# A gated graph network with routed experts: expert weights prepared earlier, the gated step in another order, the product of gate and state on VectorE

## The chip, the cores and the metric

The kernel runs on one core of a Trainium2 chip. The metric is the device time of one execution in microseconds; lower is better. Engines are called TensorE (PE, matrix products and transposes), VectorE (DVE), ScalarE (ACT), GpSimd (POOL) and SyncE (SP, which here only issues transfers).

## What is computed

Four residual blocks on 8192 tokens of 128 features (128 graphs of 64 nodes): a gated graph network, a mixture of experts, a relational graph network and a second mixture of experts. The change touches the first two.

```python
def _L0_gnn_ref(x, adj, weight, w_ih, w_hh, b_ih, b_hh):   # gru_cell: r, z, n gates
    A = (adj != 0).astype(x.dtype)
    h = x
    for i in range(3):
        m = jnp.einsum('bnd,de->bne', h, weight[i])
        aggr = jnp.einsum('bst,bsd->btd', A, m)
        h = _gru_cell(aggr, h, w_ih, w_hh, b_ih, b_hh)   # n = tanh(i_n + r*h_n); (1-z)*n + z*h
    return h
...
x = x + _L0_gnn_ref(_layernorm(x), adj, ...)
x = x + _L0_ffn_ref(_layernorm(x), ...)     # top 2 of 8 experts, relu, 128 -> 512 -> 128
x = x + _L1_gnn_ref(_layernorm(x), ...)     # relational, mask adj == r
x = x + _L1_ffn_ref(_layernorm(x), ...)     # layer norm, top 2 of 8 experts, gelu
```

## The kernel before

Values that need more than half precision are held as two half-precision parts, a high one and a low one; a "pass" is three matmuls of 128x512 (lines 349 to 351) that multiply such pairs. The high part is an eviction by ScalarE, the low part a subtraction by VectorE.

The kernel is a row of phases, each ended by a barrier of all engines: setup; `first_norm` (layer norm of all tokens, 16 groups of 4 tiles); `gated_graph`; `experts` "1"; `relational`; `experts` "2" and the last combination. Each engine has its own instruction stream, and semaphores order them.

`gated_graph` works in 4 quads of 4 groups (512 tokens each). A quad has 12 steps, three layers of four groups; so there are 48 steps, m = 0 to 47. Step m aggregates group p of layer l over its neighbours (`aggregate`), and does the gates for the group of the step before (n = m - 1) and the state for the one before that (n = m - 2). The bodies named `step` of each engine write this order out by hand. Four PSUM banks hold the gates: BR (reset), BZ (update), BH (hidden part of the new gate) and BN (its input part). Before the change TensorE does the hidden parts of all three (`h_parts`), then the aggregate, then `agg_parts` for BR, BN and BZ. ScalarE evicts the aggregate (`agg_high`, line 905), then takes reset (909), new (922), update and its complement counter (914, 917) and the high half of the new state (`h_his`, 926). VectorE does the low half of the aggregate (1005), `inner` (1010 and 1014), the new gate times counter, called fresh here (in `state`, 1019), the sum with the kept part (1023), and `h_los` (1027). The product of update gate and old state is GpSimd's (line 1167), which waits for the update gate and thereby is paced by the steps.

A quad's first layer starts from rows that first norm wrote. SP transposes them by DMA into the state (`begin`, line 749), and GpSimd adds the two halves into H (1162). While a quad runs, the quad before it is routed (`router`): its result is added to X (`end`), normalised (`stats`, GpSimd's root at 373, `norms`, high, low), transposed by DMA on SP (`turn`, 756), multiplied into scores, and ranked; then GpSimd sends the rows of the quad to their experts' slots in DRAM, one indirect transfer per 128 rows (line 561), three a step.

Behind the loop the last quad is routed alone. Then a weight section loads the weights of both mixtures, 2 MB each: W1 and W2 of the first are split into halves (975, 1120), transposed on TensorE (885) and put into SBUF (983); those of the second are scaled and split in four parts and kept in DRAM (`kept`, 991, 1120, 776). The routing's scratch lies in W2's place until then. MASK, which held adjacency != 0, is rewritten as adjacency == 1 for the relational phase (1111).

`experts` goes over 39 blocks of 512 rows. At its start SP loads three blocks and their tags (1238, 1244), and GpSimd makes the last quad's 32 sends; ScalarE evicts the first half of a block (1344).

## Time and profile before

| | us |
|---|---|
| median of three runs | 1659.37 (1648.53 to 1675.69) |
| the profiled execution | 1655.05 |
| its span, first to last instruction | 1653.2 |
| first norm | 36.0 to 89.7 |
| gated loop, 48 steps | 89.7 to 478.7 |
| routing of the last quad | 478.7 to 531.5 |
| weight section | 531.5 to 598.2 |
| first experts | 598.2 to about 950 |

| engine | busy us | share of the span |
|---|---|---|
| TensorE | 951.0 | 58% |
| VectorE | 939.6 | 57% |
| GpSimd | 768.0 | 46% |
| ScalarE | 756.1 | 46% |

The mean granted clock of TensorE is 0.751 of full speed. Busy shares are means over all phases, whose limits differ; the rows further down are read stage by stage. A name such as `a_state` covers several tiles that share one buffer.

### The profile page before, as it was taken

The numbers are of one execution on the slowest core, as the hardware profiler recorded it, in microseconds if no ns is written. First come the engines' busy times: TensorE is split into PE (matmuls) and PEld (weight loads), VectorE is DVE, ScalarE is ACT, GpSimd is POOL, SyncE is SP. The second block draws the span as 40 slices with busy tenths as digits, with TensorE's granted clock in tenths as the row PEclk, the third lists the DMA queues.
The fourth block names the chain that finished last, engine by engine and source line by source line (L and its number), as shares of the span: only waits on it lengthen the run. The fifth ranks groups of instructions, "written<-read, shape, count | busy, mean of one in ns | idle before, by whom it ended". The sixth has DMA issues, their size and how long they took to land. (4 is left out here: it accounts for less than half of the span.)

```text
span 1653.2 us, 22056 instructions
## 1 busy us (share of the span) xinstructions
PE 951.0 (58%) x5281; PEld 465.5 (28%) x5282; DVE 939.6 (57%) x2405; ACT 756.1 (46%) x1300; POOL 768.0 (46%) x751
## 2 busy tenths in 40 slices
PE   1057778586731524778778515455551478888840
PEld 1023334243310412333333202222220133344320
DVE  5957878878883222455545424556654155655535
ACT  0136555464631523555655414545451266666630
POOL 3421315657564034456545701146665746656550
PEclk8579989798975666899978855555555689999975
DMA  7010111202125432343223141112101335333309
GB/s 191 0 26 1 26 26 33 51 28 62 37 62 120 141 112 57 89 91 68 56 55 71 29 155 39 39 45 68 50 33 38 75 75 111 78 72 72 75 15 305
DMA packets 234293, 114.85 MB, mean 69 GB/s; under 512 B 172829, under 2 KB 218031, under 8 KB 233681
## 3 DMA queue, kind: packets, MB, share of 16 engines
q1 hardware_dynamic: 203424, 69.07, 18.9%
q0 software_dynamic: 18176, 34.14, 6.3%
q10 hardware_dynamic: 12592, 10.49, 2.4%
q8 instruction: 41, 0.67, 0.2%
q14 instruction: 60, 0.48, 0.1%
HBM read 41.75 MB, written 51.08 MB: 56 GB/s over the span
## 5 line engine op out<-in xcount | busy, mean ns | idle before, releaser
L561 POOL DMA_INDIRECT slots<-ROWS,pos x256 | 269.3, 1052 | 165.3 <-POOLq L151 92.5
L1281 POOL DMA_INDIRECT results<-e1ys,e1home x156 | 164.4, 1054 | 146.7 <-DVE e1ys L1393 100.5
L1281 POOL DMA_INDIRECT results<-e2ys,e2home x156 | 162.6, 1042 | 114.1 <-DVE e2ys L1393 70.6
L1362 DVE SCALAR_TENSOR_TENSOR e1hs<-e1hf,e1hs 128x512 f16<-128x512 f32 x156 | 103.9, 690 | 154.7 <-ACT e1hs L1349 117.4
L1344 ACT ACTIVATE e1hf<-psum,VT 128x512 f32<-128x512 f32 x156 | 105.6, 686 | 158.2 <-PE psum L351 68.8
L1362 DVE SCALAR_TENSOR_TENSOR e2hs<-e2hf,e2hs 128x512 f16<-128x512 f32 x156 | 102.8, 689 | 106.2 <-ACT e2hs L1349 55.9
L1344 ACT ACTIVATE e2hf<-psum,VT 128x512 f32<-128x512 f32 x156 | 104.9, 687 | 110.2 <-remote 57.2
L1167 POOL TENSOR_TENSOR a_gates<-a_gates,a_state 128x512 f32<-128x512 f32 x48 | 63.5, 1323 | 164.0 <-ACT a_gates L914 163.5
L1543 POOL TENSOR_TENSOR c_rs<-c_var,mhalf 128x12 f32<-128x12 f32 (+2 forms) x19 | 37.8, 1988 | 152.9 <-DVE c_var L1800 119.5
L349 PE MATMUL psum<-e1hs,W 128*128 128x512 f16 x156 | 64.6, 414 | 64.5 <-DVE e1hs L1362 58.5
L1349 ACT ACTIVATE e2hs<-e2hf 128x512 f16<-128x512 f32 x156 | 93.5, 627 | 0.0
L1349 ACT ACTIVATE e1hs<-e1hf 128x512 f16<-128x512 f32 x156 | 93.3, 624 | 0.0
L349 PE MATMUL psum<-e1xT,W 128*128 128x512 f16 x156 | 65.4, 420 | 45.6 <-DMA e1xT<-slots 33.3
L349 PE MATMUL psum<-e2xT,W 128*128 128x512 f16 x156 | 62.3, 399 | 31.8 <-DMA e2xT<-slots 16.0
L349 PE MATMUL psum<-e2hs,W 128*128 128x512 f16 x156 | 61.6, 395 | 32.2 <-issue 18.2
L349 PE MATMUL psum<-a_state,WHH 128*128 128x512 f16 x144 | 59.4, 413 | 35.0 <-DMA a_state<-ROWS 27.2
L926 ACT ACTIVATE a_state<-a_state 128x512 f16<-128x512 f32 x48 | 30.2, 629 | 102.5 <-DVE a_state L1023 97.3
L1597 PE MATMUL psum<-relbias,ones 1*128 1x256 f16 x128 | 38.2, 400 | 63.4 <-DVE c_sg L1787 59.8
L351 PE MATMUL psum<-e1xT,W 128*128 128x512 f16 x156 | 64.3, 412 | 1.0 <-issue 0.8
L1005 DVE TENSOR_TENSOR a_toks<-psum,a_toks 128x512 f16<-128x512 f32 x48 | 33.1, 690 | 55.5 <-ACT a_toks L905 49.4
L350 PE MATMUL psum<-e1xT,W 128*128 128x512 f16 x156 | 64.6, 414 | 0.0
L350 PE MATMUL psum<-e1hs,W 128*128 128x512 f16 x156 | 64.2, 412 | 0.0
(346 smaller groups left out, 2658.1 us busy)
## 6 DMA issues: line engine op xcount, KB each, us to landing
c_G<-results SPq DMA_DIRECT2D x32, 256.0 KB, 3.3
d_G<-results SPq DMA_DIRECT2D x32, 256.0 KB, 5.9
slots<-slots SPq DMA_DIRECT2D x16, 264.0 KB
slots<-ROWS,pos POOLq DMA_INDIRECT x256
kept<-a_norm SPq DMA_DIRECT2D x4, 1024.0 KB, 4.3
W<-kept SPq DMA_DIRECT2D x2, 2048.0 KB, 10.8
out_dram<-X ACTq DMA_DIRECT2D x16, 256.0 KB, 5.9
results<-e1ys,e1home POOLq DMA_INDIRECT x156
```

The costliest lines, as they stand in the source:

```text
L349: pe.matmul(out, lhs(0), rhs(0), start=start, stop=False, skip_group_check=True)
L350: pe.matmul(out, lhs(0), rhs(1), start=False, stop=False, skip_group_check=True)
L351: return pe.matmul(out, lhs(1), rhs(0), start=False, stop=stop, skip_group_check=True)
L561: pool.indirect_dma_start(out=slots, out_offset=bass.IndirectOffsetOnAxis(ap=k["pos"][:, c, t:t + 1], axis=0), in_=k["ROWS32"][:, t, :], i ...
L1005: dve.tensor_tensor(agg[p % 2][:, 1, :], AG[:, :], agg[p % 2][:, 0, :], ALU.subtract)\
L1167: pool.tensor_tensor(Z[p % 2][:, :], Z[p % 2][:, :], H[p][:, :], ALU.mult).then_inc(zh_sb, 1)
L1281: pool.indirect_dma_start(out=k["results"][m], out_offset=bass.IndirectOffsetOnAxis(ap=home[:, GT * b + q:GT * b + q + 1], axis=0), in_=ys ...
L1344: act.activation(hf[c][:, :], HB[c][:, :], func, bias=VT[:, bass.ds(e * CH + b1_col + c, 1)], scale=1 / PS).then_inc(h_f32, 1)
L1349: act.activation(hs[j][:, 0, c, :], hf[c][:, :], ACT.Copy, scale=AS).then_inc(h_hi, 1)
L1362: dve.scalar_tensor_tensor(out=hs[j][:, 1, c, :], in0=hf[c][:, :], scalar=AS, in1=hs[j][:, 0, c, :], op0=ALU.mult, op1=ALU.subtract).then_ ...
L1543: pool.tensor_tensor(rstd[s % 4][:, lo:hi], var[s % 2][:, lo:hi], k["mhalf"][:, lo:hi], ALU.pow)\
L1597: pe.matmul(o, k["ones16"][0:1, :], k["relbias"][:, s, :], start=(q % 2 == 0 and s == 0), stop=False, skip_group_check=True)
```

## The change

`first_norm` also loads the first mixture's W1 and W2 on SP's queue, splits them in pieces (`coarse` on ScalarE, `fine` on VectorE), transposes them on TensorE, and evicts them with ScalarE. At the start of `gated_graph` SP stores W2 to DRAM (`second`), since the routing's scratch still takes W2's place, and waits for the store; the experts load it back, and TensorE waits for that before the first block's second half.

The second mixture's weights go through 16 pieces of 256 KB inside the loop: SP brings and keeps them, ScalarE scales and splits, VectorE does the low half, TensorE the bias products. W1's pieces come in steps 2 to 9, one each, W2's in steps 10 to 13, two each.

The state of a quad is transposed by TensorE against the identity (`start`), evicted by ScalarE twice (`begin`) and completed by VectorE. The last quad's router transposes are TensorE's too (`late_turn`).

The gated step has a new order on TensorE, ScalarE and VectorE. VectorE takes the product (`kept_part`) and splits `inner` and `state` into four. GpSimd keeps roots and sends, four a step. The check of the adjacency's values moves into steps 8 to 10, and the rewriting of MASK into the third block of the first experts. Buffers that shared large tiles get tiles of their own.

```diff
+            def fine(i):
+                dve.wait_ge(w_hi, i + 1)
+                dve.scalar_tensor_tensor(out=piece(SPL[:, 1, :], i), in0=piece(stage[i // PARTS], i), scalar=WS,
+                                         in1=piece(SPL[:, 0, :], i), op0=ALU.mult, op1=ALU.subtract).then_inc(w_lo, 1)
...
+                if 0 <= s - 6 < 2 * PARTS:
+                    fine(s - 6)
...
+            def coarse(i):
+                act.wait_ge(loaded[i // PARTS], 16)
+                wait_from(act, w_ps, 2 * (i - PARTS) + 2)
+                act.activation(piece(SPL[:, 0, :], i), piece(stage[i // PARTS], i), ACT.Copy, scale=WS).then_inc(w_hi, 1)
+
+            def turned(i):
+                for s in range(2):
+                    act.wait_ge(w_ps, 2 * i + s + 1)
+                    act.activation(piece(W[i // PARTS][:, s, :], i), banks[(2 * i + s) % 8][:, :].bitcast(F16),
+                                   ACT.Copy).then_inc(w_sb, 1)
...
+                    for n in range(8):
+                        t = pe.transpose(banks[(2 * i + s) % 8][:, n * 64:(n + 1) * 64].bitcast(F16),
+                                         piece(SPL[:, s, :], i)[:, n * P:(n + 1) * P], ident[:, :])
+                    t.then_inc(w_ps, 1)
...
-    SEND0, SENDS = 9, 3
+    SEND0, SENDS = 9, 4
...
+        def pieces_at(m):
+
+            if 2 <= m < 2 + E:
+                return range(m - 2, m - 1)
+            return range(E + 2 * (m - 2 - E), E + 2 * (m - 1 - E)) if 2 + E <= m < 2 + E + E // 2 else ()
...
+            def bring(i):
+                e, j = i % E, i % 2
+                src = ins["L1_ffn_W1"][e] if i < E else ins["L1_ffn_W2"][e].rearrange("(c p) d -> p c d", p=P)
+                dst = raw[j] if i < E else raw[j].rearrange("p (c d) -> p c d", d=P)
+                sp.dma_start(dst, src).then_inc(piece_in[j], 16)
...
+            def keep(i):
+                e = i % E
+                sp.dma_start(k["kept"][i // E].rearrange("p (s n) -> p s n", s=2)[:, :, e * HID:(e + 1) * HID],
+                             cut[i % 2]).then_inc(piece_out[i % 2], 16)
...
+            sp.dma_start(k["second"], W2[:, :, :].rearrange("p s n -> p (s n)")).then_inc(second_kept, 16)
+            sp.wait_ge(second_kept, 16)
+            for i in range(N_PIECE):
+                if i >= 2:
+                    sp.wait_ge(piece_lo, i - 1)
+                    keep(i - 2)
+                bring(i)
+            for i in range(N_PIECE - 2, N_PIECE):
+                sp.wait_ge(piece_lo, i + 1)
+                keep(i)
+            for g in range(QUAD * (QUADS - 1)):
+                turn(g)
+            for j in two:
+                sp.wait_ge(piece_out[j], 16 * (N_PIECE // 2))
...
+            def start(g):
+
+                wait_from(pe, begun, g)
+                for q in range(GT):
+                    for s in range(2):
+                        i = pe.matmul(TR[:, q * P:(q + 1) * P], tile_of(ROWS, GT * g + q)[:, s * P:(s + 1) * P],
+                                      ident[:, :], start=(q == 0 and s == 0), stop=(s == 1), skip_group_check=True)
+                i.then_inc(start_ps, 1)
...
+            def late_turn(p):
+                g = QUAD * (QUADS - 1) + p
+                pe.wait_ge(s_lo, g + 1)
+                wait_from(pe, late_sb, p)
+                for s in range(2):
+                    for q in range(GT):
+                        i = pe.transpose(TRh[:, s, q * P:(q + 1) * P],
+                                         tile_of(ROWS, GT * g + q)[:, s * P:(s + 1) * P], ident[:, :])
+                i.then_inc(late_ps, 1)
...
+            def biases(m):
+
+                i = m - 1
+                if 0 <= i < E:
+                    pe.wait_ge(piece_in[i % 2], 16 * (i // 2 + 1))
+                    for c in range(CH):
+                        t = pe.matmul(BIAS[:, i * CH + c:i * CH + c + 1], raw[i % 2][:, c * P:(c + 1) * P],
+                                      VT[:, k["C_LNB"] + i:k["C_LNB"] + i + 1], start=True, stop=True)
+                    t.then_inc(b_ps, 1)
...
             def step(m, it, l, p):
-                if l:
-                    pe.wait_ge(h_lo, m - QUAD + 1)
-                    turn_over(p)
-                elif it:
-                    end(it - 1, p)
-                second = gates(m - 1) if m else None
-                if l:
-                    pe.wait_ge(tok_sb, 2 * QUAD * it + QUAD * (l - 1) + p + 1)
-                aggregate(m, it, l, p)
-                if second:
-                    second()
-                if it:
+                n = m - 1
+                if m < LAST:
+                    if l:
+                        turn_over(m, l, p)
+                    else:
+                        if it:
+                            end(it - 1, p)
+                        start(QUAD * it + p)
+                if n >= 0:
+                    it1, l1, p1 = gates(n)
+                    j1 = n % 2
+                    if l1 == 0:
+                        pe.wait_ge(start_lo, QUAD * it1 + p1 + 1)
+                    wait_from(pe, z_sb, n)
+                    wait_from(pe, y_sb, n)
+                    h_part(BZ, n, p1, 1)
+                    wait_from(pe, r_sb, n)
+                    h_part(BR, n, p1, 0)
+                    pe.wait_ge(agg_lo, n + 1)
+                    agg_part(BR, l1, j1, 0).then_inc(r_ps, 1)
+                    wait_from(pe, t1, n)
+                    h_part(BH, n, p1, 2).then_inc(hn_ps, 1)
+                if m < LAST:
+                    aggregate(m, it, l, p)
+                if n >= 0:
+                    agg_part(BZ, l1, j1, 1).then_inc(z_ps, 1)
+                if m < LAST and it:
                     router(it - 1, m % PER)
+                elif m < LAST:
+                    biases(m)
+                if n >= 0:
+                    wait_from(pe, t2, n)
+                    agg_part(BN, l1, j1, 2).then_inc(n_ps, 1)
 
...
+            late = lambda p: scores(QUAD * (QUADS - 1) + p)
+            late_turn(0)
+            for p in four[1:]:
+                late_turn(p)
+                late(p - 1)
+            late(QUAD - 1)
+            router(QUADS - 1, SEND0)
...
+            def begin(g, p):
+                act.wait_ge(start_ps, g + 1)
+                act.activation(H[p][:, :], TR[:, :], ACT.Copy).then_inc(begun, 1)
+                act.wait_ge(begun, g + 1)
+                act.activation(hT[p][:, 0, :], H[p][:, :], ACT.Copy).then_inc(start_hi, 1)
...
+            def parts(m):
+                for i in pieces_at(m):
+                    j = i % 2
+                    act.wait_ge(piece_in[j], 16 * (i // 2 + 1))
+                    if i < E:
+                        act.wait_ge(b_ps, i + 1)
+                        act.activation(raw[j], raw[j], ACT.Copy, scale=VT[:, k["C_LNG"] + i:k["C_LNG"] + i + 1])\
+                            .then_inc(gained, 1)
+                        act.wait_ge(gained, i + 1)
+                    wait_from(act, piece_out[j], 16 * (i // 2))
...
             def step(m, it, l, p):
+                if m >= 2:
+                    new(m - 2)
                 if l:
                     back(2 * QUAD * it + QUAD * (l - 1) + p + 1, p)
+                else:
+                    begin(QUAD * it + p, p)
+                if m >= 1:
+                    reset(m - 1)
+                if it:
+                    router(it - 1, m % PER)
+                parts(m)
                 agg_high(m, p)
                 if m >= 1:
-                    reset(m - 1, (p - 1) % 2)
+                    counter(m - 1)
                 if m >= 2:
-                    new(m - 2, p % 2)
+                    h_his(m - 2)
                 if m >= 1:
-                    update(m - 1, (p - 1) % 2)
-                if it:
-                    router(it - 1, m % PER)
-                if m >= 2:
-                    h_his(m - 2, (p - 2) % QUAD)
+                    update(m - 1)
...
+            def kept_part(n):
+                j = n % 2
+                dve.wait_ge(z_sb, n + 1)
+                dve.tensor_tensor(Z[j][:, :], Z[j][:, :], H[n % QUAD][:, :], ALU.mult).then_inc(zh_sb, 1)
...
+            def parts(m):
+                if m < PIECES:
+                    most_of(m)
+                if m == PIECES:
+                    dve.wait_ge(counted, PIECES)
+                    dve.tensor_scalar(above[:, :], most[:, :], 2, None, ALU.is_ge).then_inc(flagged, 1)
+                for i in pieces_at(m):
+                    j = i % 2
+                    dve.wait_ge(piece_hi, i + 1)
+                    dve.scalar_tensor_tensor(out=cut[j][:, 1, :], in0=raw[j], scalar=WS, in1=cut[j][:, 0, :],
...
             def step(m, it, l, p):
+                if m >= 2:
+                    kept_part(m - 2)
+                    fresh(m - 2)
+                if m >= 1:
+                    inner(m - 1)
+                if m >= 2:
+                    state(m - 2)
                 if it and l == 0:
                     end(QUAD * (it - 1) + p)
                 agg_low(m, p)
+                if l == 0:
+                    begin(QUAD * it + p, p)
                 if m >= 1:
-                    inner(m - 1, (p - 1) % 2)
+                    inner_sum(m - 1)
                 if m >= 2:
-                    state(m - 2, p % 2, (p - 2) % QUAD)
+                    h_los(m - 2)
                 if it:
                     router(it - 1, m % PER)
-                elif m < PIECES:
-                    most_of(m)
-                if m >= 2:
-                    h_los(m - 2, (p - 2) % QUAD)
+                parts(m)
...
             def step(m, it, l, p):
-                if l == 0:
-                    pool.wait_ge(begun[p], 64 * (it + 1))
-                    pool.tensor_tensor(H[p][:, :], hT[p][:, 0, :], hT[p][:, 1, :], ALU.add).then_inc(start_H, 1)
-                    pool.wait_ge(start_H, QUAD * it + p + 1)
-                    if it:
-                        norm_root(QUAD * (it - 1) + p)
-                pool.wait_ge(z_sb, m + 1)
-                pool.tensor_tensor(Z[p % 2][:, :], Z[p % 2][:, :], H[p][:, :], ALU.mult).then_inc(zh_sb, 1)
+                if it and l == 0:
+                    norm_root(QUAD * (it - 1) + p)
                 b, n = gone(m)
                 if b >= 0:
                     for i in range(n, min(n + SENDS, 2 * T)):
...
+            if m == 0:
+                sp.dma_start(W2[:, :, :].rearrange("p s n -> p (s n)"), k["second"]).then_inc(second_in, 16)
...
+            if m == 0:
+                pe.wait_ge(second_in, 16)
...
+                if m == 0 and isinstance(b, int) and b == RING - 1:
+                    for h in range(2):
+                        half = slice(h * NODES, (h + 1) * NODES)
+                        dve.tensor_scalar(k["MASK"][half, :, half], k["ADJ"][half, :, :], 1, None, ALU.is_equal)
```

## Rows read from the trace of the kernel before

**Rows 1.** Windows: stretch, length, busy us and count of each engine, granted clock, DMA share, GB/s

```profile
36.00:89.70 53.70, 0.00 (x0) 0.00 (x0) 48.71 (x256) 11.35 (x17) 20.10 (x16) 0.50 0.00 0
89.70:179.50 89.80, 65.83 (x387) 31.47 (x388) 57.95 (x72) 48.99 (x74) 20.20 (x15) 0.89 0.07 14
179.50:276.00 96.50, 69.31 (x471) 34.98 (x470) 76.83 (x165) 53.84 (x87) 29.56 (x24) 0.88 0.11 24
276.00:373.20 97.20, 71.03 (x479) 35.63 (x477) 78.87 (x162) 54.12 (x86) 61.65 (x54) 0.88 0.18 45
373.20:478.70 105.50, 69.01 (x471) 33.82 (x469) 89.33 (x192) 58.09 (x94) 67.82 (x58) 0.90 0.19 44
478.70:598.20 119.50, 29.29 (x282) 25.76 (x282) 46.83 (x111) 33.38 (x45) 30.41 (x27) 0.56 0.46 128
```

**Rows 2.** Timeline, a regular step: start, us, engine, line, instruction, [idle before, releaser]

```profile
129.51 0.60 ACT L905 ACTIVATE a_toks<-psum 128x512 f16<-128x512 f32 x1 [0.71 <-PE psum L807]
...
131.92 0.38 PE L350 MATMUL psum<-a_state,WHH 128*128 128x512 f16 x1
...
132.13 0.38 PE L351 MATMUL psum<-a_state,WHH 128*128 128x512 f16 x1
132.22 1.26 POOL L1167 TENSOR_TENSOR a_gates<-a_gates,a_state 128x512 f32<-128x512 f32 x1 [5.55 <-ACT a_gates L914]
132.34 1.69 DVE L1019 SCALAR_TENSOR_TENSOR a_toks<-a_gates 128x512 f32<-128x512 f32 x1
...
137.12 0.60 ACT L905 ACTIVATE a_toks<-psum 128x512 f16<-128x512 f32 x1 [0.71 <-PE psum L807]
```

**Rows 3.** Lines in the gated loop: busy us, mean ns, idle before

```profile
L561 POOL DMA_INDIRECT slots<-ROWS,pos x73 | 81.7, 1119 | 18.7 <-issue 18.3 <-DVE a_mv L367 0.3
...
L1019 DVE SCALAR_TENSOR_TENSOR a_toks<-a_gates 128x512 f32<-128x512 f32 x48 | 57.7, 1203 | 0.0
...
L1027 DVE TENSOR_TENSOR a_state<-a_state 128x512 f16<-128x512 f32 x48 | 33.8, 705 | 10.0 <-ACT a_state L926 9.4
```

**Rows 4.** Timeline where the second quad starts: SP queue, ScalarE

```profile
205.39 5.10 SPq L749 DMA_TRANSPOSE a_state<-ROWS  x4
...
216.16 0.60 ACT L905 ACTIVATE a_toks<-psum 128x512 f16<-128x512 f32 x1 [7.12 <-PE psum L807]
```

**Rows 5.** Timeline between loop and experts: SP queue, GpSimd, VectorE

```profile
489.85 32.83 SPq L756 DMA_TRANSPOSE a_norm<-ROWS  x16
...
493.29 1.03 POOL L561 DMA_INDIRECT slots<-ROWS,pos  x1 [0.20 <-issue]
...
517.01 0.96 POOL L561 DMA_INDIRECT slots<-ROWS,pos  x1 [0.30 <-issue]
...
497.99 4.71 DVE L1111 TENSOR_SCALAR MASK<-ADJ 64x4096 f16<-64x4096 int32 x2
...
524.35 0.19 DVE L1044 TENSOR_TENSOR S<-psum,gate_b 128x32 f32<-128x32 f32 x1 [3.46 <-PE psum L351]
...
531.45 4.42 DVE L1120 SCALAR_TENSOR_TENSOR a_toks<-a_state,a_toks 128x4096 f16<-128x4096 f32 x1
```

**Rows 6.** Timeline at the start of the experts: SP queue, GpSimd, ScalarE

```profile
607.62 0.00 SPq L1244 DMA_DIRECT2D e1label<-slots  x1
...
599.11 0.96 POOL L561 DMA_INDIRECT slots<-ROWS,pos  x1 [81.14 <-POOLq L151]
...
624.21 0.69 ACT L1344 ACTIVATE e1hf<-psum,VT 128x512 f32<-128x512 f32 x1 [13.67 <-remote]
```

**Rows 7.** Timeline, VectorE, one step of a first layer, third quad

```profile
284.36 0.69 DVE L1005 TENSOR_TENSOR a_toks<-psum,a_toks 128x512 f16<-128x512 f32 x1
...
292.44 0.69 DVE L1005 TENSOR_TENSOR a_toks<-psum,a_toks 128x512 f16<-128x512 f32 x1
```

**Rows 8.** DMA issues: tile, queue, count, KB each, median us to landing

```profile
c_G<-results SPq DMA_DIRECT2D x32, 256.0 KB, 3.3
...
W<-kept SPq DMA_DIRECT2D x2, 2048.0 KB, 10.8
```

More of the change, by code:

```diff
@@ L696, in gated_graph @@
+        TT = [sb(f"a_TT{j}", [P, GW], F32) for j in two]
+        tok = [sb(f"a_tok{p}", [P, 2, GT, P], F16) for p in four]
+        agg = [sb(f"a_agg{j}", [P, 2, GW], F16) for j in two]
+        norm = [sb(f"a_norm{j}", [P, GT, P], F32) for j in two]
+        xT = [sb(f"a_xT{j}", [P, 2, GW], F16) for j in two]
         st, mv = ([sb(f"a_{n}{j}", [P, GT, w], F32) for j in two] for n, w in (("st", 6), ("mv", 2)))
         rstd = [sb(f"a_rstd{j}", [P, GT], F32) for j in two]
[L700 removed]
@@ L757, in turn @@
                         .then_inc(turned[g % 2], 16)
-            def step(m, it, l, p):
-                if l == 0:
-                    begin(QUAD * it + p, p)
-                if it and 2 <= m % PER < 2 + QUAD:
-                    turn(QUAD * (it - 1) + m % PER - 2)
-            steps(sp, step)
-            for p in four:
-                turn(QUAD * (QUADS - 1) + p)
-            sp.wait_ge(lo, 1)
-            sp.dma_start(stage[0][:, :].rearrange("p (e h) -> p e h", e=E),
-                         ins["L1_ffn_W1"].rearrange("e d h -> d e h")).then_inc(loaded[0], 16)
```

358 lines of the change are left out of this document (172 added, 186 removed).

## The prediction

> **What bounds the kernel now.** I read first the busy time of each engine by stage [rows 1], then one regular step of the gated loop on all engines [rows 2], then the groups of instructions by line [rows 3], then the places where the loop stands still [rows 4], then what lies between the loop and the experts [rows 5], and the start of the experts [rows 6].
>
> In [rows 1] no engine fills a stage. First norm is nearly VectorE alone: 48.7 of 53.7 us, TensorE empty. The gated loop takes 89.8 + 96.5 + 97.2 + 105.5 = 389.0 us, with TensorE at 66 to 71 us a quad and VectorE at 58 to 89; the last figure contains the drain, about 8 us. Between the loop and the experts lie 119.5 us in which no engine reaches 47 us.
>
> Why the loop is slow although nobody is full is seen in [rows 2]. From one agg_high of ScalarE (line 905) to the next 7.6 us pass. TensorE needs 0.21 us a matmul, 0.645 us a pass of three; six passes, the aggregate and the turn-over (about a pass each) are 5.2 us. The step is a ring through all engines: update gate, new gate, VectorE's fresh, state, h_his, then back to TensorE. GpSimd's product (line 1167, 1.26 us) runs at the same time as VectorE's fresh (line 1019), which then takes 1.69 us instead of 0.69. Over the loop fresh has a mean of 1203 ns [rows 3].
>
> Four times the loop stops for the state's DMA transposes: 5.1 us on SP's queue for four, and agg_high then sits idle 7.1 us instead of 0.7 [rows 4].
>
> The 119.5 us behind the loop are two serial things: the routing of the last quad, held by 16 DMA transposes (32.8 us), until the last scores at 524.35 and the end of placing at 531.45; then all the expert weights, 66.7 us [rows 5].
>
> **The change, part by part.** The sum stands against the profiled execution: 1655.05 us, span 1653.2; that is 0.3% under the median of 1659.37, inside what the three runs differ by.
>
> *A, first norm: +8.* VectorE gets eight fine instructions of 128x1024. A 128x4096 one took 4.42 us [rows 5], so a quarter is 1.1, and eight are 8.9. The stage is VectorE's, so it is paid; the unrolled loop may give back a little. ScalarE's coarse, turned and own work, some 3.6 us a group by the same scaling, stays under VectorE's 4.2 (53.7/16 is 3.4, plus 1.1, less idle); the transposes have an empty TensorE, the loads (4 MB) idle queues. If ScalarE led instead, +14; if everything overlaps, +4.
>
> *B, gated loop: -16.* The new ring of a layer above the first is: counter, h_his and update on ScalarE, three at 0.6 = 1.9 (an eviction is 0.60 in [rows 2]); then four passes (BZ h, BR h, BR agg, BH h), 2.6; the aggregate, under a pass, 0.65; BZ agg, 0.65: 5.8 us against 7.6. The product is now VectorE's, for which the nearest row is fresh without its hold, 0.69; the hold of 1.0 goes. VectorE has seven instructions of 0.69 in such a step, 4.8, so the ring leads. In the three steps of a quad that also carry the selection (524.35 to 531.45 is 7.1 us, some 2.4 a step) VectorE leads with 7.2. In the four steps of a first layer VectorE leads already: 8.1 us in [rows 7], less the hold 1.0, plus product and low half of the new state 1.4, 8.5. A quad: 4 x 8.5 + 3 x 7.2 + 5 x 5.8 = 84.6. The granted clock of 0.88 means a quarter of the time at 1.2 GHz, where the 3.9 us of TensorE in a plain step double: 5 x 0.25 x 3.9, some 4.5, so 89 a quad. Three quads lose about 8 each, -24, which holds the state stalls that go (TensorE transposes now).
>
> The first quad gets work: its start waits for W2's store, nearest row 10.8 us for 2 MB, then a piece of 256 KB, 3.3 [rows 8], so first gates come at about 15 us instead of 11. The eight steps of W1's pieces are a ring of their own: SP keeps and brings (3.8), biases and BN on TensorE, then VectorE to the end of the step, 7.5 us; the four steps with two pieces cost about 9. First quad +4, the next one +4 for the two pairs that reach it. B is -24 + 8 = -16. Bounds: -30 if the clock costs nothing and the start hides; 0 or a little more if the pieces or VectorE lead everywhere.
>
> SP's queue loses the state's transposes, so nothing stands behind them; but the router's transposes (turn) now stand behind all 16 pieces. Those end by the second quad's second step, just when the first turn is wanted.
>
> GpSimd sends four instead of three rows, unpaced by the product. A send comes every 1.25 us (493.29 to 517.01, 20 sends in [rows 5]); four are 5.0 us, inside any step, so I cost them at nothing; they pause for the norms' roots in first-layer steps.
>
> *C, between loop and experts: -83.* The weight section goes. What is left: GpSimd's 20 sends and four roots (estimate: a send's time each), 24 x 1.25 = 30 us after some 3 for the first statistics; VectorE's chain ends at about the same time: the last root at 16, normalising, hi, lo, transposes on TensorE, scores about 6, selection 7.1, so 29 to 30. GpSimd's last 14 sends run back to back, and under such a chain releases of TensorE come late (below), +3. So 36 us instead of 119.5. Bounds 31 and 48.
>
> *D, start of the experts: +4.* W2 is loaded again: SP issues it behind three loads and tags, by 607.62, and 10.8 us later, at 618.5, TensorE may begin the first block's second half. Cover: ScalarE waits in any case until 624.2 [rows 6]. If that cover is gone: 10.8. MASK, 4.7 us of VectorE [rows 5], goes into a block here, where VectorE has half its time free: 1 to 4.7. Together +1 to +15, I take +4.
>
> Sum: 1655 + 8 - 16 - 83 + 4 = 1568.
>
> **The rivals.**
> 1. *The loop gains nothing*: pieces and VectorE eat the shorter ring; the edit of the order does not do what it says. For: VectorE has 79 us of 97 in a quad already. Against: holds and stalls go for certain. 1568 + 16 = 1584.
> 2. *The experts wait in full* for W2 and MASK, 15 instead of 4: 1579. Against: the cover named.
> 3. *All as good as the bounds*: clock free, tail 32: 1568 - 14 - 4 - 5 = 1545.
> 4. *Each added send holds VectorE as the product did.* 96 sends instead of 73 in the loop, 23 x 1.0: 1591. Against: h_los, with two operands in SBUF, has a mean of 705 ns in the same loop, under 73 sends [rows 3]. The Trainium skill, GPSIMD Engine Reference, 1. Specifications, speaks for it: GpSimd shares SBUF interfaces with VectorE, and instructions with two SBUF inputs contend. The trace agrees for the product (1.69 us), not for sends.
> 5. *Chains of sends delay TensorE's releases inside the loop.* In [rows 6] sends run back to back from 599.11, and ScalarE, ready about 11 us later, starts only at 624.21 after 13.7 us, with a "remote" release. With the product's pacing gone, each quad has a chain of 12 sends (15 us), then four of 5 us with roots between. If work stopped through the first and for a third of the others: 22 x 3 + 10 in the tail, 1644. Against: a chain of 12 ends just where the delay began.
> 6. *Other side: TensorE stays at 1.2 GHz in the loop.* It then needs 10.3 us a step (5.2 doubled), 48 x 10.3 + 23 for start and drain = 517, +128 on 389: 1712. It decides from an average step of 9.1 us, where the loop eats the 71 that the rest gains. For: 0.50 in first norm. Against: 0.88 to 0.90 with longer gaps than the new order leaves. The Trainium skill, TensorE: Matmul & The Clock Gate, Part 1, holds that idle is the throttled state and activity releases it; the trace agrees (0.50 empty, 0.89 in the loop), and by that this case is the rarer.
>
> **How the numbers follow.** Forecast 0.50, rivals 1 to 6: 0.15, 0.10, 0.11, 0.04, 0.06, 0.04. A measurement of this kernel can tell about 2% from no change, so faster means under 1626. Forecast and rivals 1 to 4 lie there, 0.90; rival 5 is within 2%, 0.06; rival 6 slower, 0.04. The range 1540 to 1605 holds all that is faster, with C's bound of 48 or D's of 15 on top of rival 1, and leaves out rivals 5 and 6.
>
> **What would show it.** First norm about 62 us. Regular steps of 5.8 to 6.3 us in layers two and three, 8.5 in the first; fresh at 0.69; no idle of 7 us at a quad's start. A first quad near 94 us. Some 36 us from the last h_los to the experts. Experts' first block no later against its phase than now. Wrong would be: releases marked remote inside the loop, clock under 0.8 there, SP's turn late in the second quad, or TensorE idle at the second half of block 0 beyond 26 us into the experts.

## The result and the profile after

The changed kernel takes 1576.6 us (median of ten runs, 1557.3 to 1597.5) against 1662.3 (ten runs); the ratio is 0.950, 95% interval 0.944 to 0.957; it compares only the fast runs of each, those within 1.5% of the fastest of their kernel. Forecast were 1568 us and a range of 1540 to 1605. The profiled execution took 1558.8 us (span 1556.9), 96 under that of before.

The windows of the changed kernel, in the columns of [rows 1]:

```profile
36.50:96.90 60.40, 15.28 (x128) 12.91 (x128) 56.67 (x264) 33.52 (x41) 21.38 (x16) 0.50 0.20 70
96.90:194.30 97.40, 77.23 (x513) 44.49 (x513) 65.32 (x108) 67.45 (x108) 0.00 (x0) 0.91 0.29 93
194.30:280.40 86.10, 68.63 (x490) 36.65 (x491) 76.51 (x183) 60.43 (x97) 17.30 (x14) 0.92 0.14 39
280.40:363.70 83.30, 64.79 (x505) 35.53 (x505) 73.40 (x179) 59.29 (x95) 43.33 (x39) 0.97 0.16 42
363.70:458.40 94.70, 69.21 (x504) 37.42 (x505) 84.45 (x218) 61.08 (x97) 43.45 (x39) 0.90 0.14 35
458.40:498.50 40.10, 8.08 (x109) 6.92 (x106) 18.34 (x81) 6.72 (x10) 22.31 (x22) 0.50 0.10 34
```

First norm takes 60.4 us instead of 53.7. The four quads take 97.4, 86.1, 83.3 and 94.7, together 361.5 instead of 389.0. From the loop to the experts pass 40.1 us instead of 119.5. That is +6.7, -27.5 and -79.4, in sum -100; the experts' first result is written 100 us earlier too (554.1 instead of 654.4). Of these 100 the profile keeps 96, since from there on the first experts took 20 us less and the second 24 us more, both within what these phases vary by (below).

One regular step of an upper layer, from the timelines of ScalarE, TensorE and VectorE:

```profile
322.81 0.60 ACT L999 ACTIVATE a_agg<-psum 128x512 f16<-128x512 f32 x1 [0.41 <-PE psum L852]
...
328.55 0.60 ACT L999 ACTIVATE a_agg<-psum 128x512 f16<-128x512 f32 x1 [0.41 <-PE psum L852]
...
325.30 0.39 PE L350 MATMUL psum<-a_hT,WHH 128*128 128x512 f16 x1 [0.48 <-ACT a_Z L1012]
...
326.22 0.68 DVE L1125 TENSOR_TENSOR a_Z<-a_Z,a_H 128x512 f32<-128x512 f32 x1
326.82 0.68 DVE L1131 SCALAR_TENSOR_TENSOR a_TT<-a_TT,a_Y 128x512 f32<-128x512 f32 x1
```

From one agg_high to the next (line 999) pass 5.74 us, where it was 7.6 [rows 2]. TensorE's first pass of a step waits 0.48 us for the update gate (1012), as the ring of the prediction has it. The product (1125) and fresh (1131) take 0.68 each, back to back. The groups by line say the same for the whole loop; fresh has a mean of 682 ns, where it was 1203 [rows 3]:

```profile
L621 POOL DMA_INDIRECT slots<-ROWS,pos x78 | 86.7, 1111 | 101.0 <-DVE pos L615 79.0 <-issue 21.9
...
L1143 DVE TENSOR_TENSOR a_hT<-a_H,a_hT 128x512 f16<-128x512 f32 x48 | 32.8, 682 | 0.5 <-ACT a_hT L1023 0.4
L1131 DVE SCALAR_TENSOR_TENSOR a_TT<-a_TT,a_Y 128x512 f32<-128x512 f32 x48 | 32.7, 682 | 0.0
```

The experts' first result does not come later after their start than before. SP's queue, GpSimd and TensorE:

```profile
509.28 0.70 SPq L1381 DMA_DIRECT2D W<-second  x1
...
498.54 0.95 POOL L621 DMA_INDIRECT slots<-ROWS,pos  x1 [9.48 <-POOLq L152]
...
554.09 0.99 POOL L1406 DMA_INDIRECT results<-e1ys,e1home  x1 [14.66 <-DVE e1ys L1520]
...
518.36 0.61 PE L350 MATMUL psum<-e1xT,W 128*128 128x512 f16 x1 [11.27 <-issue]
```

W2's load is issued at 509.3, and TensorE, which has stood idle for 11.3 us, goes on at 518.4, 9.1 us after the issue. But the first result leaves 55.6 us after the first send, as before (599.1 to 654.4 is 55.3).

Two things came otherwise than in the forecast's sum. In the third and the fourth quad one step of 10.85 us stands among those of 5.74. GpSimd, TensorE, ScalarE and VectorE there:

```profile
346.12 1.15 POOL L621 DMA_INDIRECT slots<-ROWS,pos  x1 [22.06 <-DVE pos L615]
...
361.14 0.96 POOL L621 DMA_INDIRECT slots<-ROWS,pos  x1 [0.30 <-issue]
...
357.93 0.61 PE L852 MATMUL psum<-MASK,ROWS 128*128 128x128 f16 x8
...
357.87 0.60 ACT L988 ACTIVATE a_H<-psum 128x512 f32<-128x512 f32 x1 [1.98 <-remote]
...
363.69 0.60 ACT L999 ACTIVATE a_agg<-psum 128x512 f16<-128x512 f32 x1 [2.23 <-remote]
...
362.30 0.75 DVE L1113 SCALAR_TENSOR_TENSOR a_TT<-psum,gru_b,a_R 128x512 f32<-128x512 f32 x1 [5.48 <-remote]
```

Twelve sends run back to back from 346.1 to 362.1. From some 10 us on (begin's eviction, line 988, had waited 2.0 at 357.9) ScalarE and VectorE get what TensorE has finished only late, with the releaser "remote". The aggregate (852) was done at 358.5, and agg_high (999) takes it at 363.7; inner (1113) stands idle for 5.5 us, part of it for a reset that was late itself. The chain at the end of the second quad cost less: its last step took 7.8 us. The same in the tail, where the last 14 sends run in a row:

```profile
471.62 1.03 POOL L621 DMA_INDIRECT slots<-ROWS,pos  x1 [0.20 <-issue]
...
488.10 0.96 POOL L621 DMA_INDIRECT slots<-ROWS,pos  x1 [0.30 <-issue]
...
481.71 0.19 DVE L1161 TENSOR_TENSOR S<-psum,gate_b 128x32 f32<-128x32 f32 x1 [4.16 <-remote]
...
491.71 0.29 DVE L607 TENSOR_TENSOR W<-psum,base 128x128 f32<-128x128 f32 x1 [5.78 <-remote]
...
497.91 0.17 DVE L696 CAST end_row<-base 128x8 int32<-128x8 f32 x1 [4.48 <-PEq L152]
```

The last scores, the ranks and the barrier at the end of the phase wait 4.2, 5.8 and 4.5 us. GpSimd's own last send ends at 489.1, 30.7 us into the tail and 9.5 us ahead of the first send of the experts.

The first quad is longer than before (95.1 us from first agg_high to the thirteenth, before 88.7). VectorE, SP's queue and TensorE in one round:

```profile
132.13 0.68 DVE L1179 SCALAR_TENSOR_TENSOR a_cut<-a_raw,a_cut 128x512 f16<-128x512 f32 x1
...
138.30 0.69 DVE L1120 TENSOR_TENSOR a_TT<-a_TT,psum 128x512 f32<-128x512 f32 x1 [0.73 <-PE psum L352]
...
140.10 0.68 DVE L1179 SCALAR_TENSOR_TENSOR a_cut<-a_raw,a_cut 128x512 f16<-128x512 f32 x1
...
133.41 0.61 SPq L804 DMA_DIRECT2D a_raw<-in_L_ffn_W_dram  x1
...
136.54 1.05 PE L927 MATMUL psum<-VT,a_raw 128*128 128x1 f32 x8 [0.43 <-DMA a_raw<-in_L_ffn_W_dram]
```

The fine part of one piece starts at 132.1; it frees a buffer, and the next load into it is issued at 133.4. The bias products start at 136.5, the moment that load has landed; then come BN's pass, the inner sum at 138.3 and the next fine part at 140.1. This is a ring of 7.97 us, and five of the first six rounds take 7.4 to 8.0. The other, 9.2, falls into a step in which TensorE's granted clock was 0.69 (1.00 is 2.4 GHz and 0.50 is 1.2 GHz); in the steps before and after it was 1.00.

### The profile page after: what moved, and what is told of

Same layout as the page of the kernel before. It is cut to its first block and busy times, and to the rows that moved or that the text cites. A ratio compares the mean times of both kernels' runs of the same rounds, so it can differ in the third digit from the quotient of the medians.

```text
span 1556.9 us, 22299 instructions
## 1 busy us (share of the span) xinstructions
PE 950.5 (61%) x5441; PEld 476.2 (31%) x5442; DVE 919.0 (59%) x2479; ACT 783.9 (50%) x1345; POOL 692.5 (44%) x687
## 5 line engine op out<-in xcount | busy, mean ns | idle before, releaser
L621 POOL DMA_INDIRECT slots<-ROWS,pos x256 | 264.7, 1034 | 174.5 <-DVE pos L615 79.8
L1406 POOL DMA_INDIRECT results<-e1ys,e1home x156 | 169.1, 1084 | 121.7 <-DVE e1ys L1520 78.7
L1489 DVE SCALAR_TENSOR_TENSOR e2hs<-e2hf,e2hs 128x512 f16<-128x512 f32 x156 | 103.1, 689 | 141.9 <-ACT e2hs L1476 88.7
L1471 ACT ACTIVATE e2hf<-psum,VT 128x512 f32<-128x512 f32 x156 | 105.4, 687 | 134.9 <-remote 73.4
L374 POOL TENSOR_TENSOR a_rstd<-a_mv,mhalf 128x4 f32<-128x4 f32 x16 | 22.1, 1379 | 164.2 <-DVE a_mv L368 164.0
L1476 ACT ACTIVATE e2hs<-e2hf 128x512 f16<-128x512 f32 x156 | 93.5, 626 | 0.0
L350 PE MATMUL psum<-a_hT,WHH 128*128 128x512 f16 x144 | 59.2, 411 | 53.1 <-ACT a_Z L1012 36.2
L350 PE MATMUL psum<-e1xT,W 128*128 128x512 f16 x156 | 63.0, 404 | 44.0 <-issue 21.8
L350 PE MATMUL psum<-e2xT,W 128*128 128x512 f16 x156 | 63.5, 407 | 33.1 <-DMA e2xT<-slots 13.7
L1814 ACT ACTIVATE c_sg<-psum 128x256 f32<-128x256 f32 x32 | 12.3, 383 | 105.6 <-PE psum L352 103.4
L352 PE MATMUL psum<-e2xT,W 128*128 128x512 f16 x156 | 63.4, 406 | 0.5 <-issue 0.4
L352 PE MATMUL psum<-e1xT,W 128*128 128x512 f16 x156 | 63.0, 404 | 1.1 <-issue 1.0
L351 PE MATMUL psum<-e2xT,W 128*128 128x512 f16 x156 | 63.6, 408 | 0.0
```

What stands on the lines that cost most here:

```text
L350: pe.matmul(out, lhs(0), rhs(0), start=start, stop=False, skip_group_check=True)
L351: pe.matmul(out, lhs(0), rhs(1), start=False, stop=False, skip_group_check=True)
L352: return pe.matmul(out, lhs(1), rhs(0), start=False, stop=stop, skip_group_check=True)
L374: pool.tensor_tensor(rstd[:, :], mv[:, :, 1] if var is None else var, k["mhalf"][:, 0:GT], ALU.pow).then_inc(sems[3], 1)
L621: pool.indirect_dma_start(out=slots, out_offset=bass.IndirectOffsetOnAxis(ap=k["pos"][:, c, t:t + 1], axis=0), in_=k["ROWS32"][:, t, :], i ...
L1406: pool.indirect_dma_start(out=k["results"][m], out_offset=bass.IndirectOffsetOnAxis(ap=home[:, GT * b + q:GT * b + q + 1], axis=0), in_=ys ...
```

## The experiments

Every length below is read off the timelines: quads from the agg_high of steps 0, 12, 24 and 36 to the next, the fourth to the end of the last h_los; the time is that of the profiled execution; the tail from there to the first send of the experts; the start from that send to the first result. Us throughout.

| kernel | quad 1 | 2 | 3 | 4 | loop | tail | start | time |
|---|---|---|---|---|---|---|---|---|
| before | 88.7 | 96.6 | 97.1 | 105.4 | 387.9 | 120.4 | 55.3 | 1655.1 |
| changed | 95.1 | 86.1 | 83.3 | 94.7 | 359.2 | 40.2 | 55.5 | 1558.8 |
| c0_again | 94.0 | 88.3 | 86.3 | 102.4 | 371.0 | 40.3 | 55.8 | 1566.6 |
| e1_product_back | 98.7 | 85.7 | 84.9 | 97.8 | 367.1 | 41.9 | 55.5 | 1582.4 |
| e3_before_product_vector | 86.2 | 93.8 | 95.7 | 106.5 | 382.2 | 118.3 | 56.4 | 1669.4 |
| e4_old_tensor_order | 94.9 | 93.2 | 92.8 | 97.4 | 378.4 | 40.3 | 55.9 | 1578.2 |
| e2_paced | 93.7 | 85.7 | 82.5 | 99.7 | 361.6 | 40.8 | 55.9 | 1564.7 |
| e5_pieces_first | 94.1 | 87.6 | 86.0 | 93.8 | 361.5 | 40.2 | 55.7 | 1568.7 |
| e6_dma_state | 102.3 | 92.8 | 89.5 | 104.3 | 388.9 | 40.6 | 55.6 | 1586.8 |
| e7_sends8 | 95.0 | 87.4 | 104.2 | 116.3 | 403.0 | 37.2 | 55.1 | 1610.2 |
| e8_four_pieces | 80.2 | 84.9 | 85.2 | 94.9 | 345.3 | 40.3 | 55.3 | 1536.6 |
| e9_reload_twice | 94.6 | 86.0 | 87.1 | 93.5 | 361.1 | 40.2 | 56.1 | 1565.7 |
| e10_four_paced3 | 80.7 | 82.9 | 79.1 | 92.5 | 335.2 | 44.0 | 55.9 | 1552.9 |
| e11_best | 78.8 | 83.5 | 78.2 | 93.1 | 333.6 | 40.3 | 55.8 | 1532.9 |

**What repeats.** The changed kernel, nothing edited.

> The changed kernel once more, nothing edited, to see which stages repeat. Theory: the loop (first agg_high to last h_los), first norm, and the stretch from loop to experts repeat within 3 us, and what differs between executions lies in the two expert phases, which follow the granted clock. Rival: the loop itself varies by 10 us or more, so that differences of that size between kernels can't be read from one profile.

The tail and the start repeat within 0.3 us, and so do most plain steps (those of the upper layers that carry no selection and no late release): 5.73 to 5.77 in both. The loop doesn't: 371.0 against 359.2. Two things differ in it. One is TensorE's granted clock in the first layers: the first four steps of the third quad took 9.36, 5.99, 9.16 and 8.70 us here, at a clock of 0.64, 1.00, 0.81 and 0.80; in the changed profile they took 5.86, 6.44, 7.89 and 9.62, at 1.00, 1.00, 1.00 and 0.82. The plain steps behind them ran at 1.00 in both. The other is late releases: in the fifth step of the fourth quad ScalarE and VectorE wait 2.2, 2.0 and 1.7 us for "remote" here and not there, and it takes 10.26 us instead of 6.43. So the rival holds for the loop as a whole; below, single steps decide, and sums only from 12 us on.

The two expert phases vary too, though all that the change adds to the code of the experts is in the first. From the first to the last send of results the first took 295 us before, 275 in the changed profile and 285 here; the second took 262, 287 and 274. Over all the kernels of the table they range from 275 to 296 and from 262 to 294.

**Is it the product?** It goes back to GpSimd, or alone to VectorE in the kernel before.

```diff
# e1_product_back, GpSimd's step (VectorE's kept_part goes)
                 if it and l == 0:
                     norm_root(QUAD * (it - 1) + p)
...
+                pool.wait_ge(z_sb, m + 1)
+                pool.tensor_tensor(Z[m % 2][:, :], Z[m % 2][:, :], H[p][:, :], ALU.mult).then_inc(zh_sb, 1)
```

> The product of update gate and old state goes back to GpSimd, everything else of the change stays. Theory (the new order sets the step, VectorE has slack in the upper layers): fresh takes up to 1.7 us again beside the product, but the step of the upper layers stays within 0.3 us of 5.74, and the loop grows by 5 to 15 us, mostly in the first layers. Rival (the product on GpSimd was the brake): steps lengthen by the 1.0 us of the hold, the loop by 40 us or more.

```profile
L1293 POOL TENSOR_TENSOR a_Z<-a_Z,a_H 128x512 f32<-128x512 f32 x48 | 69.8, 1455 | 175.3 <-ACT a_Z L1012 174.9 <-issue 0.2
...
L1143 DVE TENSOR_TENSOR a_hT<-a_H,a_hT 128x512 f16<-128x512 f32 x48 | 42.4, 883 | 0.5 <-ACT a_hT L1023 0.4
L1131 DVE SCALAR_TENSOR_TENSOR a_TT<-a_TT,a_Y 128x512 f32<-128x512 f32 x48 | 39.9, 831 | 1.6 <-ACT a_TT L1017 1.3
```

GpSimd's product takes 1455 ns, and VectorE's fresh (1131) has a mean of 831 and h_los (1143) of 883 beside it, where both had 682. Yet all plain steps but one stay between 5.74 and 6.57 us (the one took 7.54), and the loop at 367 lies between the two executions of the changed kernel. This edit also paces the sends, as GpSimd now waits for the update gate ahead of its product. Beside the kernel that only paces them (e2_paced below, loop 361.6, two of its plain steps at 6.4 to 6.5) the product's place costs 5.5 us of the loop, which is less than what repeats. So the theory holds for the loop, not to its 0.3 us for each step: in the new order the holds mostly fall into VectorE's slack. The Trainium skill, GPSIMD Engine Reference, 1. Specifications, has GpSimd and VectorE share SBUF interfaces, with contention where VectorE's instruction has two inputs in SBUF; these means agree for the product. The 78 sends of the loop of the changed kernel leave both lines at 682.

```diff
# e3_before_product_vector, VectorE's state of the kernel before (GpSimd's product goes, its wait for the gate stays)
             def state(n, j, p):
+                if n % PER < QUAD:
+                    dve.wait_ge(start_H, QUAD * (n // PER) + p + 1)
+                dve.wait_ge(z_sb, n + 1)
+                dve.tensor_tensor(Z[j][:, :], Z[j][:, :], H[p][:, :], ALU.mult).then_inc(zh_sb, 1)
```

> The kernel before, with only the product moved to VectorE; sends stay paced by the update gate. Theory (the product alone is little: VectorE gets 0.69 in series and loses a hold of up to 1.0): the regular step goes from 7.6 to about 7.3 us, the loop of 389 us by 0 to -14. Rival (the product's place is the gain of the gated step): the step falls to about 6.6, the loop by 40 us or more.

```profile
326.67 0.60 ACT L905 ACTIVATE a_toks<-psum 128x512 f16<-128x512 f32 x1 [0.71 <-PE psum L807]
...
333.87 0.60 ACT L905 ACTIVATE a_toks<-psum 128x512 f16<-128x512 f32 x1 [0.71 <-issue]
```

The step is 7.20 us, 0.4 less, and the loop 382: the theory again. By itself, in the old order, the product's place is worth 0.4 of the 1.87 us that a step lost.

**Is it TensorE's order?**

```diff
# e4_old_tensor_order, TensorE's step
+                    wait_from(pe, r_sb, n)
+                    h_part(BR, n, p1, 0)
                     wait_from(pe, z_sb, n)
                     wait_from(pe, y_sb, n)
                     h_part(BZ, n, p1, 1)
-                    wait_from(pe, r_sb, n)
-                    h_part(BR, n, p1, 0)
-                    pe.wait_ge(agg_lo, n + 1)
-                    agg_part(BR, l1, j1, 0).then_inc(r_ps, 1)
                     wait_from(pe, t1, n)
                     h_part(BH, n, p1, 2).then_inc(hn_ps, 1)
...
                     aggregate(m, it, l, p)
                 if n >= 0:
+                    pe.wait_ge(agg_lo, n + 1)
+                    agg_part(BR, l1, j1, 0).then_inc(r_ps, 1)
+                    wait_from(pe, t2, n)
+                    agg_part(BN, l1, j1, 2).then_inc(n_ps, 1)
                     agg_part(BZ, l1, j1, 1).then_inc(z_ps, 1)
```

> TensorE takes the gates in the order of before (all hidden parts, aggregate, then the input parts reset, new, update), all else as changed. Theory (TensorE's order makes the shorter ring): reset comes a pass and an aggregate later, so inner, state, h_his and update do, and the step of the upper layers goes from 5.74 to about 7 us, the loop up by 30 to 45 us. Rival (ScalarE's and VectorE's order, or the stalls that went, made the gain): step within 0.3 us of 5.74, loop up by 5 us at most.

```profile
364.72 0.59 ACT L998 ACTIVATE a_agg<-psum 128x512 f16<-128x512 f32 x1
...
371.09 0.59 ACT L998 ACTIVATE a_agg<-psum 128x512 f16<-128x512 f32 x1
```

Plain steps take 6.37 us: 0.63 more than 5.74, half of what the theory said, and the loop grows by 7 to 19. Both expectations miss. Of the 1.87 us, then, about 0.4 go with the product (in the old order) and 0.63 with TensorE's order (in the new one). The other 0.8 are not shown by a run: they are left for what this kernel still has of the change, ScalarE's and VectorE's order above all, which no run takes alone, and the parts need not add up.

**The state by DMA again.** SP brings the state by four DMA transposes a group, GpSimd adds H; `start` and `begin` go on TensorE, ScalarE and VectorE.

```diff
# e6_dma_state, SP
+            def begin(g, p):
+                wait_from(sp, end_ps, g - QUAD + 1)
+                for q in range(GT):
+                    sp.dma_start_transpose(hT[p][:, :, q * P:(q + 1) * P], tile_of(ROWS, GT * g + q)[:, 0:2 * P])\
+                        .then_inc(brought[p], 16)
```

> The state of each quad is transposed by DMA on SP's queue again and H added by GpSimd, as before the change; the gated order, the product and the sends stay as changed, and the first pieces go ahead of W2's store. Theory (the DMA transposes held the quad's start): a step of 12 us or more at the start of the second to fourth quad, each quad 5 to 8 us longer than with TensorE's transposes. Rival (the first layer is bound by VectorE and hides them, and VectorE is spared a low half): quads within 2 us, or up to 3 shorter.

```profile
313.07 5.05 SPq L815 DMA_TRANSPOSE a_xT<-ROWS  x4
318.17 2.54 SPq L821 DMA_TRANSPOSE a_hT<-ROWS  x2
...
324.71 0.61 PE L350 MATMUL psum<-a_hT,WHH 128*128 128x512 f16 x1 [6.70 <-DMA a_hT<-ROWS]
```

A group's state waits in SP's queue behind the router's four transposes (313.1 to 318.1), and TensorE stands 6.7 us. Steps of 13.4, 13.9 and 15.7 us appear at the starts of the second to fourth quad, and quads two to four are some 5 us longer than the mean of the two executions of the changed kernel. The theory holds by those steps; the first quad, 7 us longer, was not foreseen.

**The sends.** Paced by the update gate, or eight a step.

```diff
# e2_paced, GpSimd's step
                 if it and l == 0:
                     norm_root(QUAD * (it - 1) + p)
+                pool.wait_ge(z_sb, m + 1)
# e7_sends8
-    SEND0, SENDS = 9, 4
+    SEND0, SENDS = 9, 8
```

> The changed kernel with GpSimd's sends paced again: in each step it waits for the update gate before its four sends; the product stays on VectorE. Theory (twelve sends in a row hold up releases): the steps of 10.8 us at the end of the third and fourth quad become 5.7, the wait of 5.5 us for a remote release ahead of inner goes, the loop is 10 us shorter; the other steps of the upper layers stay at 5.74. Rival (those steps are long for another reason, the placing or the start of the next quad): they stay at 10.8.

```profile
356.99 0.60 ACT L999 ACTIVATE a_agg<-psum 128x512 f16<-128x512 f32 x1 [0.40 <-PE psum L852]
...
363.00 0.60 ACT L999 ACTIVATE a_agg<-psum 128x512 f16<-128x512 f32 x1 [0.68 <-PE psum L852]
...
408.40 0.69 DVE L1120 TENSOR_TENSOR a_TT<-a_TT,psum 128x512 f32<-128x512 f32 x1 [4.21 <-remote]
```

The steps of 10.85 become 6.0, as the theory has it. But the wait comes up later: through the next first layer four sends a step leave GpSimd gaps of 0.6 to 2.5 us a step, and just behind that layer inner sum waits 4.2 us for a remote release, in a step of 11.1. The loop is no shorter.

> Eight sends a step instead of four, not paced: 24 in a row after each placing, two a root left for the tail. Theory (long chains hold up releases): the last steps of a quad lengthen to 10 to 20 us each, the loop grows by 15 us or more; the tail from the last h_los to the experts, which then has no chain of 14, falls from 40 to about 33 us. Rival (chain length is not what delays): loop as before within 3 us, tail down all the same.

```profile
404.58 0.96 POOL L621 DMA_INDIRECT slots<-ROWS,pos  x1 [0.30 <-issue]
...
392.80 0.61 PE L852 MATMUL psum<-MASK,ROWS 128*128 128x128 f16 x8
...
415.24 0.60 ACT L999 ACTIVATE a_agg<-psum 128x512 f16<-128x512 f32 x1 [9.19 <-remote]
...
408.97 0.75 DVE L1113 SCALAR_TENSOR_TENSOR a_TT<-psum,gru_b,a_R 128x512 f32<-128x512 f32 x1 [15.63 <-remote]
```

With 24 sends in a row steps of 26.2 and 27.6 us stand in quads three and four, longer than the 10 to 20 that were expected. At 409.0 inner has stood idle for 15.6 us, and the aggregate (852) that TensorE finished at 393.4 is evicted at 415.2. The loop grows to 403. It is the length of the chain. The last scores, the ranks and the barrier of the tail, now without a chain beside them, are seen on VectorE:

```profile
532.30 0.19 DVE L1161 TENSOR_TENSOR S<-psum,gate_b 128x32 f32<-128x32 f32 x1 [1.11 <-PE psum L352]
...
537.78 0.29 DVE L607 TENSOR_TENSOR W<-psum,base 128x128 f32<-128x128 f32 x1 [1.31 <-PE psum L597]
...
540.47 0.17 DVE L696 CAST end_row<-base 128x8 int32<-128x8 f32 x1 [0.97 <-PEq L152]
```

They wait 1.1, 1.3 and 1.0 us instead of 4.2, 5.8 and 4.5: with the chain of 14 these waits are 11 us longer. The tail of the changed kernel can have lost at most 9.5 of them, the time behind GpSimd's last send. (This tail is 37.2 all the same, where 33 was expected, as its first root stood behind the chain of 24.)

**The first quad.** First only the order on SP's queue, then four buffers.

```diff
# e5_pieces_first, SP
+            bring(0)
+            bring(1)
             sp.dma_start(k["second"], W2[:, :, :].rearrange("p s n -> p (s n)")).then_inc(second_kept, 16)
-            sp.wait_ge(second_kept, 16)
-            for i in range(N_PIECE):
-                if i >= 2:
-                    sp.wait_ge(piece_lo, i - 1)
-                    keep(i - 2)
-                bring(i)
+            for i in range(2, N_PIECE):
+                sp.wait_ge(piece_lo, i - 1)
+                keep(i - 2)
+                bring(i)
```

> SP brings the first two pieces ahead of W2's store and doesn't wait for the store (VectorE does, where it needs the place). Theory (the store and the wait stand ahead of the first bias products): TensorE's wait of some 9 us for pieces shrinks, the first quad is 4 to 7 us shorter. Rival (the store's traffic slows the pieces as much, or the start has another wait): first quad within 2 us of 94 to 95.

94.1 us: the rival. The store is off the path; what follows it is the ring.

```diff
# e8_four_pieces: raw has two tiles more, over xT; SP
+            for i in four:
+                bring(i)
             sp.dma_start(k["second"], W2[:, :, :].rearrange("p s n -> p (s n)")).then_inc(second_kept, 16)
...
+            for i in range(N_PIECE):
+                sp.wait_ge(piece_lo, i + 1)
+                keep(i)
+                if i + QUAD < N_PIECE:
+                    bring(i + QUAD)
```

> The changed kernel with four buffers for the pieces instead of two (the two new ones lie in the router's transposed tiles, idle in the first quad), the first four loads ahead of W2's store, no wait of SP for the store. Theory (the first quad runs in a ring of SP's load, bias products, BN, inner sum, fine part, of 7.97 us a step): the ring is gone, the eight steps of W1's pieces take 6.2 to 6.8 us instead of 7.97, the first quad 82 to 87 us instead of 94 to 95; the rest unchanged. Rival (the start, or the work the pieces bring to ScalarE and VectorE, sets it): first quad 92 or more.

```profile
133.15 0.58 ACT L998 ACTIVATE a_agg<-psum 128x512 f16<-128x512 f32 x1
...
139.48 0.58 ACT L998 ACTIVATE a_agg<-psum 128x512 f16<-128x512 f32 x1
...
132.83 0.95 PE L926 MATMUL psum<-VT,a_raw 128*128 128x1 f32 x8
```

Steps of 6.33 us, bias products without a wait, a first quad of 80.2, even under the 82 to 87 that were expected: the ring was the cause. The ratio to before is 0.940 (0.933 to 0.947).

**The experts' cover.**

```diff
# e9_reload_twice, SP of the experts; TensorE waits for 32
+                for again in range(2):
+                    if again:
+                        sp.wait_ge(second_in, 16)
+                    sp.dma_start(W2[:, :, :].rearrange("p s n -> p (s n)"), k["second"]).then_inc(second_in, 16)
```

> The experts load W2 back twice, one load after the other, and TensorE waits for both: the transfer costs about 10 us more. Theory (the reload lies under the late releases that GpSimd's 32 sends cause): the stretch from the first send of the experts to the first collected result stays within 4 us of 55.5. Rival (the reload is on the path): it grows by 8 to 11 us.

```profile
529.90 0.60 PE L350 MATMUL psum<-e1xT,W 128*128 128x512 f16 x1 [18.88 <-issue]
...
502.26 0.96 POOL L621 DMA_INDIRECT slots<-ROWS,pos  x1 [9.48 <-POOLq L152]
...
558.34 0.99 POOL L1409 DMA_INDIRECT results<-e1ys,e1home  x1 [15.78 <-DVE e1ys L1523]
```

TensorE goes on at 529.9, 27.6 us after the first send instead of 19.8, and the first result leaves after 56.1 instead of 55.5: the reload is covered.

**Both remedies together.** Four buffers, and paced sends: three a step, then three with four in the loop's last steps.

```diff
# e10_four_paced3, over e8_four_pieces
-    SEND0, SENDS = 9, 4
+    SEND0, SENDS = 9, 3
+                pool.wait_ge(z_sb, m + 1)
# e11_best, over e10_four_paced3
+    SEND0, SENDS = 9, (3, 3, 4)        # by quad
```

> Four buffers for the pieces and sends paced by the update gate, three a step as before the change. Theory (three paced sends delay no release in the loop, and the ring of pieces is gone): no step above 10 us in the second half of quads, no remote wait over 3 us in the loop; loop 345 to 352 us; the tail has 23 sends and four roots instead of 20 and grows from 40 to 42 to 45; total 8 to 14 us under the changed kernel. Rival (the delays come from the amount of sends, not their rows): loop as in the run with four buffers alone.

No step over 6.8 us is left in the upper layers of quads three and four; the loop is 335, ten less than with four buffers alone and ten less than expected; the tail grows to 44.0. The theory holds, with a larger gain in the loop than it gave. In the time the gain over four buffers alone is not seen: four executions have a median of 1550.1 us, and beside them four with four buffers alone 1551.9 (before, 1650.1).

> The version that the runs point to: four buffers for the pieces with their loads ahead of W2's store, sends paced by the update gate, three a step after the first two placings and four in the last three steps of the loop. Expected: loop 333 to 340 us as with three paced sends everywhere, tail 40 instead of 44, so some 25 us under the changed kernel and 4 under the run with three sends; time 1540 to 1555 us, ratio to before 0.930 to 0.940. If four paced sends delay releases in the drain, the last two steps of the loop lengthen to over 8 us and the tail stays at 44.

The last step of the third quad is 5.74 us, the loop 333.6, the tail 40.3. The median of six executions is 1536.1 us (1528.9 to 1559.9), the ratio 0.928 (0.922 to 0.934): lower than forecast for it, and well under the changed kernel's 0.950 (0.944 to 0.957). Its interval just touches that of four buffers alone.

## Why the prediction was right

Time and direction came as forecast: -87 on the profiled execution's 1655, and -96 in the profile, -86 between the medians. The tail's main term and the ring of the plain step held; other terms did not, and what they missed by partly cancels. The terms one by one:

*A, first norm*: +8 forecast, +6.7 measured; VectorE's fine parts.

*B, the loop*: -16 forecast; by agg_high to h_los -29 in the first and -17 in the second execution, so the sum was right within what repeats. Its terms were not all. The ring of a plain step, 5.8, was 5.74, with the wait where it was put. The three steps with the selection, 7.2 each, took 6.7, 5.8 and 6.1. A step of a first layer, 8.5, had a mean of 7.5 and 8.3 in the third quad: 5.9 to 7.9 us in the steps at a granted clock of 1.00, and 8.7 to 9.6 in those at 0.64 to 0.82. The half clock's 4.5 us a quad were put on the plain steps; those of the third quad ran at 1.00 in both executions, and the half clock fell on the first layers instead.

What came into the upper layers was given to rival 5 with 0.06: one step a quad lengthened by 5 us in quads three and four. The rival's mechanism was right, its size was not: 5 us a chain instead of 22, since twelve sends end soon after the delay begins; 24 sends gave 18 to 21 in quad three. So the step "I cost them at nothing" failed for the four unpaced sends, and releases marked remote inside the loop, which the prediction had named as a sign of being wrong, did appear. The first quad's ring was 7.97 instead of 7.5 a step, the quad 97 instead of 94.

*C, the tail*: 36 forecast, 40.1 measured. GpSimd's sends and roots end 30.7 us into it, where 33 were forecast; what was mis-sized is the term for the last 14 sends, 3, which measured up to 9.5.

*D, the experts' start*: +4 forecast, nothing measured; the cover held with room for a second load. What MASK cost in the third block can't be told: that phase took 275 us in the one execution of the changed kernel and 285 in the other.

Behind the experts' first result nothing was forecast but MASK. The stages up to there gave 100 us in the first execution of the changed kernel and 86 in the second, and the two expert phases moved by 10 to 24 us, one down and one up. That the medians differ by 86, beside a forecast of 87, is therefore in part luck.

Rival 1 (the loop gains nothing) and rival 6 (half clock throughout) are out by the steps; rival 4 (sends hold VectorE) is out by h_los at 682 ns. Rival 4 also counted 96 sends in the loop, where 78 were made: nearly all the others are the 20 of the tail, which term C has.

## What to carry to other kernels

Where no engine is full, write down the ring of one step, whose work must end before whose begins, and order each engine so that the ring is shortest; here moving one operation off a contended engine gave 0.4 us a step, and TensorE's order 0.63. Price a chain of GpSimd's indirect transfers by its length: three a step, paced, delayed nothing in the loop here, and twelve in a row delayed others. A double buffer whose refill stands in a step's own chain is no buffer; two more tiles, over storage that is idle then, gave 14 us.

## What was not expected of the hardware

Releases of TensorE reach ScalarE and VectorE late while GpSimd issues indirect transfers in a row. From about 10 us into a chain at 1.26 us a send the engines stood idle for 2 to 5.5 us at a time with 12 sends and for up to 15.6 with 24, and the work went on when the chain had ended. Why is open: the profile names the releaser only as remote.

Single steps at the start of a quad differ by up to 3.8 us between two executions of one program, with a granted clock of 0.64 to 0.82 in the one and 1.00 in the other, or with late releases in the one alone; an expert phase differs by 10 to 13 us. Most plain steps of the upper layers repeat to 0.04 us.
